# Four of the five multi-head attentions of a four-layer decoder: transposes two slots behind the scores instead of three, value products three instead of four

### Which function is being tuned?

```python
def _L3_xattn_ref(query, key, value, key_padding_mask, Wq, Wk, Wv, Wo, bo):
    ...
    scores = jnp.einsum('bqhd,bkhd->bhqk', q, k) * scale
    mask = key_padding_mask[:, None, None, :]
    scores = jnp.where(mask, scores, jnp.asarray(NEG_INF, scores.dtype))
    attn = jax.nn.softmax(scores, axis=-1)
    out = jnp.einsum('bhqk,bkhd->bqhd', attn, v)
    out = out.reshape(B, Sq, D)
    return out @ Wo.T + bo
...
    x = x + _L3_xattn_ref(_layernorm(x, axis=-1), ctx_1024, ctx_1024, mask_BxS2_bf1, ...)
    x = x + _L3_ffn_ref(_layernorm(x, axis=-1), L3_ffn_w_gate, L3_ffn_w_up, L3_ffn_w_down)
    return x
```

### What does the change do?

Only `attend` is changed, which sets the order of the steps, the same for every engine; no instruction is added or removed and no buffer is changed. For items of A3 the order stays. For the others the turn of item n-2 now stands behind S and soft of slot n and ahead of the fills (before: the turn of item n-3, ahead of S), the val of item n-3 stands ahead of S (before: the val of item n-4), and the norm of item n-3 stands behind soft (before: of item n-4). So between the turn and the val of one item there are now only the fills of one slot, where there was an S step too, and turn, val and norm of an item come a slot earlier against the fills.

```diff
         while n < len(items) + 5 or n <= max(fills, default=0):
-            if at(n - 4):
+            if at(n - 4) and at(n - 4)[0] == A3:
                 out.append(("val",) + at(n - 4))
             if at(n - 5) and at(n - 5)[0] == A3:
                 out.append(("o3", at(n - 5)[1]))
-            if at(n - 3):
+            if at(n - 3) and at(n - 3)[0] == A3:
                 out.append(("turn",) + at(n - 3))
+            if at(n - 3) and at(n - 3)[0] != A3:
+                out.append(("val",) + at(n - 3))
             if at(n):
                 out.append(("S",) + at(n))
             cur, prev = at(n - 1), at(n - 2)
             prev = prev if prev and prev[0] == A3 else None
             if cur or prev:
                 out.append(("soft", cur, prev))
-            if at(n - 4) and at(n - 4)[0] != A3:
-                out.append(("norm",) + at(n - 4))
+            if at(n - 2) and at(n - 2)[0] != A3:
+                out.append(("turn",) + at(n - 2))
+            if at(n - 3) and at(n - 3)[0] != A3:
+                out.append(("norm",) + at(n - 3))
             out.extend(fills.get(n, []))
             n += 1
```

### What does the profiler show before the change?

One profiled execution on the slowest core, in us unless ns is written; L12 is line 12 of the kernel. 1 busy time (PEld: TensorE's weight loads), 2 busy tenths in 40 slices (PEclk: granted clock), 3 DMA queues, 4 the chain that ended last, 5 costly groups with the idle time before them and its releaser, 6 DMA issues. The chain is left out here.

```text
span 742.4 us, 13987 instructions
## 1 busy us (share of the span) xinstructions
PE 584.2 (79%) x5668; PEld 443.7 (60%) x5668; DVE 497.7 (67%) x1124; ACT 305.9 (41%) x550; POOL 122.9 (17%) x90
## 2 busy tenths in 40 slices
PE   4796896247998968747899989987987879889744
PEld 2354565136787845536778867775864657766522
DVE  4478677766658577755784473959457677649875
ACT  3454442114334426424233344444334353436346
POOL 3001102301223210140222231111121011510000
PEclk9989999567999979968999999999999898999955
DMA  9002000000131130100122212533004220000000
GB/s 340 36 8 80 2 2 2 0 1 14 51 100 51 43 114 2 44 1 1 43 72 89 95 44 73 135 98 93 1 6 107 62 57 2 2 2 2 2 1 29
DMA packets 17302, 35.40 MB, mean 48 GB/s; under 512 B 1747, under 2 KB 12118, under 8 KB 16982
## 3 DMA queue, kind: packets, MB, share of 16 engines
q1 hardware_dynamic: 17238, 34.50, 15.4%
HBM read 25.58 MB, written 0.52 MB: 35 GB/s over the span
## 5 line engine op out<-in xcount | busy, mean ns | idle before, releaser
L595 PE MATMUL score<-parts 128*128 128x512 f32 x576 | 160.5, 416 | 11.5 <-DVE pw L1251 5.4
L1251 DVE TENSOR_TENSOR pw<-score,pT 128x512 f32<-128x512 f32 x96 | 65.9, 688 | 89.4 <-ACT pT L1483 89.2
L595 PEld LDWEIGHTS score<-parts 128*128 128x128 f32 x576 | 105.0, 195 | 31.9 <-DVE pw L1251 5.2
L1483 ACT ACTIVATE pT<-score 128x512 f32<-128x512 f32 x96 | 57.2, 597 | 156.9 <-PE score L595 156.9
L595 PEld LDWEIGHTS ptb<-moe,pw 128*128 128x128 f32 x768 | 99.7, 193 | 8.1 <-issue 2.4
L595 PE MATMUL ptb<-moe,pw 128*128 128x128 f32 x768 | 101.4, 277 | 0.0
L1575 POOL TENSOR_TENSOR parts<-moe,parts 128x512 fp32r<-128x512 f32 (+1 forms) x32 | 58.4, 1824 | 194.5 <-ACT parts L1471 194.4
L1545 POOL TENSOR_TENSOR rstd<-ve,mhalf 128x4 f32<-128x4 f32 x28 | 29.0, 1037 | 278.0 <-DVE ve L1048 278.0
L1417 ACT ACTIVATE pw<-pw 128x1024 f32<-128x1024 f32 x40 | 42.3, 1057 | 73.7 <-DVE pw L984 73.6
L1411 ACT ACTIVATE pT<-ptb 128x512 f32<-128x512 f32 x80 | 43.8, 594 | 47.5 <-PE ptb L753 47.2
L601 PE MATMUL unit<-sA,y 128*128 128x128 f32 x96 | 21.0, 361 | 49.3 <-DVE y L1054 33.8
(11 more groups left out here) (211 smaller groups left out, 874.7 us busy)
## 6 DMA issues: line engine op xcount, KB each, us to landing
moe<-in_w SPq DMA_DIRECT2D x16, 768.0 KB, 4.3
vb<-km SPq DMA_DIRECT2D x64, 128.0 KB, 2.4
moe<-in_w SPq DMA_DIRECT2D x16, 384.0 KB, 3.2
moe<-in_w3qkv SPq DMA_DIRECT2D x1, 1536.0 KB, 6.5
sB<-in_packB SPq DMA_DIRECT2D x1, 1024.5 KB, 9.3
sA<-in_packA SPq DMA_DIRECT2D x1, 899.5 KB, 5.2
km<-in_wf SPq DMA_DIRECT2D x1, 768.0 KB, 4.2
x<-in_x SPq DMA_DIRECT2D x2, 256.0 KB, 4.3
```

The lines of the kernel that those rows point to most:

```text
L595: return nc.tensor.matmul(o, l, r, start=first, stop=last, **kw)
L1251: v.tensor_tensor(pr[:, k % 4, :], score[k % 2][:, 512:1024], sg[:, k % 2, :], ALU.mult)\
L1483: a_.activation(sg[:, k % 2, :], score[k % 2][:, 0:512], ACT.Silu).then_inc(silued, 1)
```

### How long did it take before?

| | |
|---|---|
| time, median of 3 runs | 742.49 us (740.79 to 743.2) |
| the profiled execution, its own time | 744.21 us |
| its span in the trace | 742.4 us |
| TensorE matmul busy | 584.2 us (79%) |
| VectorE busy | 497.7 us (67%) |
| ScalarE busy | 305.9 us (41%) |
| GpSimd busy | 122.9 us (17%) |
| granted TensorE clock, mean | 0.897 of full |
| TensorE waits in front of an op for VectorE's division (oT, L994) | 5.2 us in 5 waits |

### Faster or slower?

Change in run time: +4.0%.

The changed kernel takes 772.55 us (median of 5 runs, 770.52 to 776.76) against 742.49 us before (740.79 to 743.57). The ratio is 1.0405, 95% interval 1.0375 to 1.0436: 30 us slower, where 3 us had been forecast.

The account below looks back on a forecast made before the run. TensorE's order was taken to bound the slots without fills, VectorE and the fills' chains sharing the rest of the attentions. About 7 us lost less 4 us gained gave +3 us: 745.5 us, range 739.5 to 750.

Parts of the forecast that it names:

- 7 us lost: Bare slots of X0, X3, A0 and A2, plus later output projections in X0 and X3: together about 7 us lost.
- 4 us gained: Earlier norms remove waits of 1.29 us (A0's drain) and 1.50 us (A2's transposes); drains fill another 1.5 us: 4 us.
- only ScalarE's copy: In slots without fills, the val follows its own turn with just this copy between; about 0.65 us lost a slot.
- The slots without fills: Three slots each in X0 and X3, TensorE full, each about 0.65 us longer: 3.9 us lost.
- The other part of the 7 us: Slot 18 of X0 and X3: first output projection behind one more turn, 1.09 us each, VectorE waiting: 2 us lost.
- The 1 us for bare slots in the self-attentions: Three more bare slots in A0 and A2, where VectorE may hide the loss: perhaps 1 us lost.
- The slots with fills: Most slots of A0 and A2: the forecast gave them no loss.
- The 1.5 us for idle time filled in the drains: Earlier turn and val fill TensorE's idle time in the drains: an estimated 1.5 us gained.
- The rival: Drains set the stages; last norms of A0, X0, A2, X3 about 2 us earlier each: 738.5 us; faster given 0.26.

### Why was the prediction wrong?

The prediction said "slower", by 3 us, as the difference of 7 us lost in slots where TensorE is full and 4 us gained from waits that go away. It was 30 us.

- **Main cause, missed: ScalarE's order.** In the list that all engines follow, the change put the transposes of item n-2 behind the softmax of item n-1. TensorE doesn't do anything in the softmax step, so for it that place is the same as ahead of it. ScalarE takes part in both: its copies of the transposed probabilities now stand behind an exponential that waits for VectorE's subtraction, and VectorE has the fills in front of that. In one slot of A0, the self-attention of layer 0, ScalarE idled 3.11 us ahead of the exponential, in the last 2.9 of them with the transposes done, and TensorE stood still for 4.61 us. TensorE's waits for the copies rose from 3.4 to 30.0 us in all. With the copies alone put back ahead of the exponential, and all other engines left in the changed order, the kernel took 751.5 us, 1.0107 of the kernel before, instead of 772.55 us, 1.0405 of it: this accounts for 22 of the 30 us. The reverse, the kernel before with nothing but its copies put behind the exponential, took 759.63 us, 2.2% slower. The step of the prediction that failed is its sentence that between the transposes and the value products there is "only ScalarE's copy", for 0.40 us of waiting: it followed TensorE's new order and took ScalarE to be ready in each slot. ScalarE was ready in the row that the price was read from, since in the kernel before that copy stands ahead of the exponential (it started at 692.61, the exponential at 694.05).

- **The slots without fills: nearly right.** It was said that each would take 0.65 us longer, as a value product right behind its transposes waits 0.40 us for the copy and takes 0.83 us itself instead of 0.65. The 1.03 us in that sum, which the transposes take of TensorE otherwise, stand in the rows cited as the time from the products to the transposes; from the transposes to TensorE's next work it was 1.02 us, so the price stays. In X3, the cross attention of layer 3, a slot went from 3.60 to 4.25 us, in X0, that of layer 0, from 4.36 to 5.12 us. With the copies early again X3 still takes 4.25 us a slot, and with the value products behind the scores as well it is back at 3.60 us. Only the reason that TensorE is full there was half of it: VectorE worked without a break too in such a slot of X3 before, from 682.40 to 686.00. The other part of the 7 us, 1.09 us in X0 and X3 each for an output projection behind one more set of transposes, was too high where it can be read: in X3 that projection started 1.96 us after the start of the last scores instead of 1.33, 0.63 us later. The 1 us for bare slots in the self-attentions was not measured by itself.

- **The slots with fills: left out of the sum.** The prediction put no loss on them, and 1 us on the bare slots of A0 and of A2, the self-attention of layer 2, "where VectorE may hide it". There the loss was largest: 7.1 us up to the first exponential of X0 and 11.1 us from that of A2 to that of the self-attention of layer 3. VectorE being late hides nothing if the copies wait for it. It is the reason for the wait: the further VectorE is behind, the later are the exponential, the copies, the products and the next scores, up to 4.6 us at once.

- **The 4 us gained: not there.** With the copies early and the value products behind the scores, and the divisions still a slot earlier, the kernel took 746.35 us, 1.0025 of before (0.9994 to 1.0056). A wait of 1.50 us for GpSimd in A2 did go away, but TensorE's waits for the divisions were 5.2 us in that kernel, as before, and those for VectorE's subtraction 16.3 us, against 9.2 us. In the changed kernel itself the wait of 1.29 us for a division in the drain of A0 became one of 2.90 us. The 1.5 us for idle time filled in the drains was an estimate, and no run shows it.

- **The clock, not in the sum.** TensorE's busy time rose by 12.8 us for the same instructions, and the mean granted clock was 0.882 to 0.886 in all five executions, against 0.895 to 0.907 in twelve executions of the kernel before. In A2 it fell from 0.91 to 0.78; after 3 us with 0.38 us of work it went down to 0.50, and a set of scores took 1.96 us instead of 1.09. With the copies early the clock in A2 was 0.92 and TensorE's busy time 587.5 us, 3.3 us above before. So of the 32.6 us that the span grew, 19.8 us are more idle time of TensorE and 12.8 us more busy time, and by these single traces 9.5 of the 12.8 us go with ScalarE's order. How much of them is the clock was not measured by itself: value products that had waited 0.40 us took 0.83 us instead of 0.65 at full clock too.

- **The rival** said that the drains set the stages and an earlier last division would bring the kernel to 738.5 us. With the divisions a slot earlier and both losses taken away the kernel took 746.35 us, and no kernel that was run was faster than before.

The rule behind the main cause is one that the Trainium skill states (PSUM — Partial Sum Buffer, "Engine vs sequencer instructions"): the queues of ScalarE, VectorE and GpSimd are strictly first in, first out. The trace agrees: ScalarE stayed idle ahead of the exponential for 2.9 us after the transposes for the copy behind it were done.

### What carries over to other kernels?

When one list orders several engines, read a moved step once for each engine that takes part in it. For the engine that does nothing in the neighbouring step the move is free; for the one that does, it may put a short, ready copy behind an instruction that waits for a third engine. Then ask who waits for that copy: here it was the value products, and behind them the next scores and VectorE's divisions, which waited 25.1 us for TensorE instead of 7.6. And a price read from a row holds only where the other engines are in the same state as in that row; 0.40 us at a ready ScalarE became 1.6 us on average (30.0 us in 19 waits). A list of waits names only what ended each of them: in one slot of A2 a wait of 3.19 us was put down to the copy, and a division had ended only 0.5 us ahead of the products. With the copy early 2.72 us of that wait stayed.

### What was not expected of the hardware?

How much TensorE's busy time can grow with a few waits: waits of 2.5 to 4.6 us in the attentions came with 12.8 us more busy time for the same work, and the mean granted clock of the profiled executions fell from 0.897 to 0.882. The scores of the attentions went from 419 to 466 ns a matmul on average.
